# Four graph layers on one core: 16-bit plain products in layer 2, an earlier end of a sum, and the last scaling split

**Trace summary.** The page is one execution under the profiler, slowest core; times in us unless marked ns, Lnnn a source line. Parts: engine busy times, 40 slices in busy tenths (PEclk is TensorE's granted clock), DMA queues, the critical chain, the costliest instruction groups (busy, mean ns, idle before and its releaser), DMA issues.

```text
span 894.6 us, 13952 instructions
## 1 busy us (share of the span) xinstructions
PE 860.7 (96%) x5260; PEld 535.4 (60%) x5260; DVE 586.6 (66%) x1566; ACT 465.3 (52%) x635; POOL 124.5 (14%) x275
## 2 busy tenths in 40 slices
PE   1899999999999999999999999999999999999996
PEld 1779888985445455545545554587455555575565
DVE  5678978779884766766766787666634334465434
ACT  2657556656896958957877788653100000000122
POOL 1001101102000130231122012112200000010222
PEclk9999999999999999999999999999999999999998
DMA  9998676410010010100100100000000000000011
GB/s 318 364 390 301 226 256 249 114 14 30 13 13 1 1 13 1 13 1 1 13 1 1 7 1 0 4 2 1 0 1 1 1 1 1 1 2 1 32 58 65
DMA packets 24205, 56.13 MB, mean 63 GB/s; under 512 B 7757, under 2 KB 17099, under 8 KB 21579
## 3 DMA queue, kind: packets, MB, share of 16 engines
q1 hardware_dynamic: 24138, 55.24, 19.0%
HBM read 51.81 MB, written 3.42 MB: 62 GB/s over the span
## 4 chain that ended last, share of the span: by engine, by line
PE 91%; DVE 4%; issue 2%; DMA 1%; POOL 1%; ACT 0%; ACTq 0%; SPq 0%; POOLq 0%; DVEq 0%
PE sum L818 30%; PE sum L925 24%; PE sum L908 16%; PE sum L1053 8%; PE quad L891 3%; PE quad L893 3%; PE quad L832 2%; PE quad L971 2%; PE quad L990 1%; PE quad L999 1%; DMA x<-in_x_dram 1%; PE quad L796 1%; PE quad L981 1%; PE quad L808 1%; DVE little L1080 1%
## 5 line engine op out<-in xcount | busy, mean ns | idle before, releaser
L925 PE MATMUL sum<-zone,xs 128*128 128x512 f16 (+1 forms) x1092 | 232.0, 364 | 0.6 <-DVE zt L1168 0.6
L818 PE MATMUL sum<-adj_t,xs 128*128 128x256 fp8e4 (+1 forms) x1688 | 228.9, 293 | 0.7 <-DVE adj_t L1229 0.7
L818 PEld LDWEIGHTS sum<-adj_t,xs 128*128 128x128 f16 x1688 | 164.9, 99 | 48.8 <-issue 1.0
L925 PEld LDWEIGHTS sum<-zone,xs 128*128 128x128 f16 x1092 | 106.7, 98 | 113.1 <-DVE zt L1168 1.1
L1395 DVE TENSOR_TENSOR zone<-zone 128x1024 f16<-128x1024 f32 (+1 forms) x91 | 104.4, 1148 | 96.5 <-ACT zone L549 96.5
L908 PE MATMUL sum<-adj_t,xs 128*128 128x512 fp8e4 (+1 forms) x728 | 158.9, 364 | 0.0
L549 ACT ACTIVATE zone<-zone 128x1024 f16<-128x1024 f32 (+1 forms) x91 | 90.2, 991 | 92.7 <-PE sum L925 84.1
L1385 DVE SCALAR_TENSOR_TENSOR zone<-zone,columns,adj_t 128x512 f32<-128x512 f32 (+1 forms) x182 | 120.9, 707 | 0.8 <-issue 0.7
L908 PEld LDWEIGHTS sum<-adj_t,xs 128*128 128x128 f16 x728 | 71.2, 98 | 73.9 <-ACT zt L626 0.2
L483 ACT ACTIVATE zone<-slb,columns 128x512 f32<-128x512 f32 (+1 forms) x182 | 114.7, 678 | 0.3
L388 POOL TENSOR_TENSOR little<-little 128x2 f32<-128x2 f32 x52 | 16.0, 307 | 614.5 <-DVE little L1241 360.9
(11 more groups left out here) (191 smaller groups left out, 862.4 us busy)
## 6 DMA issues: line engine op xcount, KB each, us to landing
zone<-in_adj_dram SPq DMA_DIRECT2D x19, 1663.5 KB, 7.8
adj_t<-in_adj_dram SPq DMA_DIRECT2D x4, 1536.0 KB, 12.8
out_dram<-x SPq DMA_DIRECT2D x6, 512.0 KB, 2.9
x<-in_x_dram SPq DMA_DIRECT2D x2, 1280.0 KB, 7.8
zone<-in_adj_dram SPq DMA_DIRECT2D x2, 832.0 KB, 8.7
zone<-in_adj_dram SPq DMA_DIRECT2D x2, 831.5 KB, 11.9
slb<-sl_rows SPq DMA_DIRECT2D x6, 256.0 KB, 4.6
zone<-in_adj_dram SPq DMA_DIRECT2D x1, 1455.6 KB, 8.3
```

Source lines behind the costliest of these rows:

```text
L818: ins = mm(bank[:, f, 0:width], parts[:, 2 * q + mi, part, f * P:(f + 1) * P], adj_t[:, 2 * q + mi, start:start + width], start=(is_first ...
L925: ins = mm(PA[:, f, 0:width], xs[:, 2 * q + mi, part, f * P:(f + 1) * P], wr[:, g % WRS, wpart, mi, 0:width], start=(q == 0 and mi == 0 an ...
```

**Timings so far.**

| what | value |
|---|---|
| median of 3 runs | 894.59 us |
| the profiled execution: its own time / its span | 896.68 us / 894.6 us |
| granted TensorE clock over the span | 0.995 |
| TensorE (PE) busy | 860.7 us, 96% |
| VectorE (DVE) busy | 586.6 us, 66% |
| ScalarE (ACT) busy | 465.3 us, 52% |
| GpSimd (POOL) busy | 124.5 us, 14% |
| chain of waits: share of PE | 91% |
| plain products L891, 104 instructions | 27.2 us busy |
| weighted products L893, 104 instructions | 26.8 us busy |

**Task.**

```python
def _L1_gnn_ref(x, adj_a, adj_b, W_sa, a_sa, W_gcnb, b_gcnb, Wa, ba, Wb, bb):
    attn_a = sigmoid(concatenate([adj_a @ x, x], axis=1) @ Wa.T + ba)
    attn_b = sigmoid(concatenate([adj_b @ x, x], axis=1) @ Wb.T + bb)
    h = x @ W_sa
    e = where(adj_a != 0, exp(-leaky_relu(s_left[:, None] + s_right[None, :], 0.01)), 0.0)
    x_a = (e / (sum(e, axis=1, keepdims=True) + 1e-05)) @ h
    x_b = adj_b @ (x @ W_gcnb) + b_gcnb
    return sigmoid(attn_a * x_a + attn_b * x_b)

x = layernorm(x + L0(x, adj))
x = layernorm(x + _L1_gnn_ref(x, adj, adj, ...))
x = layernorm(x + L2(x, adj))
x = layernorm(x + L3(x, adj))
```

**Modification.** The plain products of layer 2 take the sum z as a high and a low 16-bit part and the weights as three 16-bit parts, three matmuls for each half of the contraction in place of one 32-bit matmul. The weights are centered, scaled by a power of two and split in chunk 0 (`gate_weights`), after which the tile `wg` takes the spilled output of `degrees`. ScalarE writes z's high part, VectorE its low part (`take_low1`). In chunk 0 the plain steps 10, 11 and 12 run back to back before the weighted steps 10, 11 and 12. At the end GpSimd gives only the inverse deviation for the last two blocks, VectorE subtracts the mean from both, ScalarE scales one and VectorE the other, and the last block is stored first.

```diff
@@ tensor: attention_products, plain steps
-                pe.wait_ge(zt_ready, ZT1 + c + 1)
+                pe.wait_ge(z_low, c + 1)
...
-                    pe.wait_ge(w1_centered, 4)
+                    pe.wait_ge(w1_rest, 3)
...
                     for k in range(2):
-                        mm(quad[:, 2 * b, 0:D + 3], zt[:, k, at:at + P], wg[:, k, :], start=(k == 0), stop=(k == 1))
+                        for i, (part, wpart) in enumerate(((0, 0), (0, 1), (1, 2))):
+                            mm(quad[:, 2 * b, 0:D + 3], z16[:, part, k, at:at + P], w1_parts[:, wpart, k, :],
+                               start=(k == 0 and i == 0), stop=(k == 1 and i == 2))
...
                 if q == 0 and c > 0:
-                    pe.wait_ge(zt_ready, ZT1 + c)
+                    pe.wait_ge(z_low, c)
...
                     for q in range(0, Q):
-                        plain_step(0, q)
+                        if q <= Q - ZLEAD:
+                            plain_step(0, q)
+                        if q == Q - ZLEAD:
+                            for ahead in range(q + 1, Q):
+                                plain_step(0, ahead)
                         weighted_step(0, q)
...
-                        if q == 2:
+                        if q == (2 if c < CH - 1 else 3):
                             attention_products(2 * (c - 1))
@@ tensor: first chunk of layer 3
-                    pe.wait_ge(zt_ready, ZT2)
+                    pe.wait_ge(z_low, CH)
@@ scalar
-                a.activation(zt[:, :, 0:width], PZ[:, :, 0:width], ACT.Copy).then_inc(zt_ready, 1)
+                a.activation(z16[:, 0, :, 0:width], PZ[:, :, 0:width], ACT.Copy, scale=ZS).then_inc(zt_ready, 1)
...
+                    if n == Q - 1:
+                        take_z(0)
                     if n > 0:
                         high(n)
...
+                        if q == 5:
+                            act.wait_ge(s1_made, 7)
+                            a.activation(w1_parts[:, 0, :, 0:D + 2], wg[:, :, 0:D + 2], ACT.Copy,
+                                         scale=s1col[:, 3:4]).then_inc(w1_high, 1)
...
-                    if c > 0 and q == (2 if c == 1 else 1):
+                    if c > 1 and q == 1:
                         take_z(c - 1)
-                    if c > 0 and q == 3:
+                    if c > 0 and q == 2:
                         take_ut(c - 1)
...
+            def scale_centered(n, k):
+
+                act.wait_ge(rstd_done, 4 * HALVES)
+                act.wait_ge(centered, 1)
+                a.activation(x32[:, n, :], x32[:, n, :], ACT.Copy, scale=rstd[:, k:k + 1]).then_inc(x_done, 1)
...
-            scale_pair(HALVES - 1)
+            scale_centered(NB - 2, (HALVES - 1) % 2 * 2)
@@ vector
+            def gate_weights(n):
+                if n == 1:
+                    v.tensor_reduce(s1col[:, 0:1], wg[:, :, 0:D + 2], AX.XY, ALU.max, apply_absolute_value=True).then_inc(s1_made, 1)
+                    v.memset(w1_parts[:, 0, :, D + 2:D + 3], 0.5).then_inc(w1_rest, 1)
+                    v.memset(w1_parts[:, 1, :, D + 2:D + 3], 0.0)
+                if n == 5:
+                    weight_scale(s1col, s1_made, 2, XS * ZS)
+                if n == 6:
+                    dve.wait_ge(w1_high, 1)
+                    v.scalar_tensor_tensor(out=w1_parts[:, 1, :, 0:D + 2], in0=wg[:, :, 0:D + 2], scalar=s1col[:, 3:4],
+                                           in1=w1_parts[:, 0, :, 0:D + 2], op0=ALU.mult, op1=ALU.subtract).then_inc(w1_rest, 1)
+                    dve.wait_ge(w1_rest, 1)
+                    v.tensor_scalar(w1_parts[:, 2, :, :], w1_parts[:, 0, :, :], ZS, None, ALU.mult).then_inc(w1_rest, 1)
+
+            def take_low1(c):
+
+                width = widths(c)
+                dve.wait_ge(zt_ready, ZT1 + c + 1)
+                v.scalar_tensor_tensor(out=z16[:, 1, :, 0:width], in0=z16[:, 0, :, 0:width], scalar=-1.0 / ZS,
+                                       in1=PZ[:, :, 0:width], op0=ALU.mult, op1=ALU.add).then_inc(z_low, 1)
...
             def unit_parts(n):
+                if 1 < c < CH and q == 1:
+                    take_low1(c - 1)
...
+            place = (HALVES - 1) % 2 * 2
+            for b in range(2):
+                dve.wait_ge(mv_done, 4 * NB - 1 + b)
+                v.tensor_scalar(x32[:, NB - 2 + b, :], x32[:, NB - 2 + b, :], mv[:, place + b, 0:1], None,
+                                ALU.subtract).then_inc(centered, 1)
+            dve.wait_ge(centered, 2)
+            dve.wait_ge(rstd_done, 4 * HALVES)
+            v.tensor_scalar(x32[:, NB - 1, :], x32[:, NB - 1, :], rstd[:, place + 1:place + 2], None,
+                            ALU.mult).then_inc(last_scaled, 1)
@@ gpsimd
+                if p < HALVES - 1:
+                    shifted_deviation(3 * HALVES + p, p % 2, pad[:, 0:2])
+                else:
+                    inverse_deviation(3 * HALVES + p, p % 2)
```

More of the change, by code:

```diff
@@ L129, in piece @@
             return ap if len(shape) == 1 else ap.rearrange("p (a b) -> p a b", a=shape[0])
-        s0col, s2col = piece(6), piece(6)
+        s0col, s1col, s2col = piece(6), piece(8), piece(6)
         vcol, kcol, mxc, mxp, bab, scu = piece(4), piece(4), piece(4), piece(3), piece(2), piece(7)
@@ L175, in four_graph_layers @@
         w0_parts = [tile.bitcast(F16).rearrange("p (k d) -> p k d", k=2) for tile in (biasg[:, :], t[:, 1, :], w02[:, 0, 0:D])]
+        w1_parts = spill[:, 0:6 * (D + 3)].bitcast(F16).rearrange("p (j k d) -> p j k d", j=3, k=2)
+        wg_bytes = wg[:, :, :].rearrange("p k d -> p (k d)").bitcast(F8)[:, 0:NP // 2]
         w2_parts = zone[:, 2 * NB * P:2 * NB * P + 6 * (D + 1)].bitcast(F16).rearrange("p (j k d) -> p j k d", j=3, k=2)
@@ L196, in four_graph_layers @@
         zlo_ready, s0_made, s2_made, s_pool = sem("zlo_ready"), sem("s0_made"), sem("s2_made"), sem("s_pool")
+        s1_made, w1_high, w1_rest, z_low, rows_scaled = sem("s1_made"), sem("w1_high"), sem("w1_rest"), sem("z_low"), sem("rows_scaled")
         w0_high, w0_rest, w2_high, w2_rest = sem("w0_high"), sem("w0_rest"), sem("w2_high"), sem("w2_rest")
@@ L215, in four_graph_layers @@
         waits_apart, xab_dots = sem("waits_apart"), sem("xab_dots")
+        last_scaled, centered = sem("last_scaled"), sem("centered")
         block = ctx.enter_context(nc.Block())
@@ L340, in _ @@
                 left_row(c)
-            sp.wait_ge(deg_part, 2 * NB)
+            sp.wait_ge(prod_done, 2 * NB)
             sp.dma_start(b1row, b31.partition_broadcast(P)).then_inc(b1_loaded, 16)
@@ L346, in _ @@
                              x32[:, bass.ds(4 * c, 4), :]).then_inc(out_stored, 16)
-            sp.wait_ge(x_done, 4 * NB)
-            sp.dma_start(out[(NB - 2) * P:(NB - 1) * P, :], x32[:, NB - 2, :]).then_inc(out_stored, 16)
+            sp.wait_ge(last_scaled, 1)
             sp.dma_start(out[(NB - 1) * P:(NB - 1) * P + TAIL_A, :], x32[0:TAIL_A, NB - 1, :]).then_inc(out_stored, 16)
             sp.dma_start(out[(NB - 1) * P + TAIL_A:N, :], x32[TAIL_A:TAIL, NB - 1, :]).then_inc(out_stored, 16)
+            sp.wait_ge(x_done, 4 * NB - 1)
+            sp.dma_start(out[(NB - 2) * P:(NB - 1) * P, :], x32[:, NB - 2, :]).then_inc(out_stored, 16)
             sp.wait_ge(out_stored, 16 * (CH + 2))
@@ L417, in _ @@
             shifted_deviation(HALVES - 1, 0, cshift[:, :])
+            pool.wait_ge(s1_made, 1)
+            g.partition_all_reduce(s1col[:, 1:2], s1col[:, 0:1], P, bass.bass_isa.ReduceOp.max).then_inc(s_pool, 1)
             n = [0]
@@ L429, in degree_roots @@
                 two = slice(2 * p, 2 * p + 2)
-                pool.wait_ge(rows_summed, p + 1)
+                pool.wait_ge(rows_summed, 2 * p + 2)
                 column(g.tensor_scalar(r3[:, two], rowsum[:, two], 1.0, None, ALU.add))
@@ L454, in _ @@
                     pool.wait_ge(x_done, 3 * NB + 2 * p - 2)
-                shifted_deviation(3 * HALVES + p, p % 2, pad[:, 0:2])
+                if p < HALVES - 1:
+                    shifted_deviation(3 * HALVES + p, p % 2, pad[:, 0:2])
+                else:
+                    inverse_deviation(3 * HALVES + p, p % 2)
         @block.scalar
@@ L595, in degrees @@
                 if k == 0:
+                    act.wait_ge(w1_rest, 2)
                     act.wait_ge(adj_padded, 1)
@@ L598, in degrees @@
                 wait(act, deg_part, k)
-                a.activation(spill[:, :], adj_t[:, m, part * (NP // 2):(part + 1) * (NP // 2)],
-                             ACT.Copy, scale=1.0 / EDGE, accum_out=degp[:, part * NB + m:part * NB + m + 1]).then_inc(deg_part, 1)
+                a.activation(wg_bytes, adj_t[:, m, part * (NP // 2):(part + 1) * (NP // 2)],
+                             ACT.Copy, scale=1.0 / EDGE, saturate=False, accum_out=degp[:, part * NB + m:part * NB + m + 1]).then_inc(deg_part, 1)
             def tanh_gates(unit):
@@ L1150, in weight_scale @@
                 link(v.tensor_scalar(col[:, 5:6], col[:, 2:3], 2.0 ** -14 / factor, None, ALU.mult))
```

(24 more changed lines are left out.)

**Effect.** Run time went down by 0.63%.

| | before | after |
|---|---|---|
| median | 894.60 us (894.52 to 894.68) | 889.03 us (888.38 to 890.18) |
| ratio, 95% interval | | 0.9937 [0.9925, 0.9950] |
| the profiled execution: its time / its span | 896.68 / 894.6 us | 890.18 / 888.4 us |
| TensorE busy | 860.7 us | 854.9 us |
| VectorE busy | 586.6 us | 601.7 us |

The kernel is 5.6 us faster, by the medians. The stage ahead of layer 2, where the edits change nothing, differs by up to 2.1 us between executions (the first weighted step starts between 206.64 and 208.71 us in the traces used here), so traces are compared from that step on: 5.7 us.

A forecast was written before the change was run, and what follows sets the result against it. The prediction took TensorE to bound the kernel: from 894.6 us, the products take off 5.7 and the end 1.1, and 0.5 is added for chunk 0 and the hand-overs, giving 888.3 us, range 886.7 to 890.8.

The forecast's parts named there:

- The main step: Layer 2: TensorE is busy practically throughout, so its products' cost and any new waits go straight into the time.
- The products bring 5.7 us: Layer 2 plain products: six 16-bit ones take 0.66 us against 0.88, gaining 0.22 us for each of 26 blocks.
- The end brings 1.1 us: Last two blocks: one scaling on each engine and no shift saves about 0.55 + 0.55 us.
- The low half of z, made by VectorE behind ScalarE's copy, loses at most a few tenths at each later chunk boundary: Later chunk boundaries: 1.73 us of room for a pass of about 1.2 us and two handoffs.
- 0.5 us allowed for chunk 0 and all hand-overs together: Chunk 0: VectorE gets some 3 to 4 us more work against 2.4 us of room; 0.5 us covers this and boundaries.
- the sum of 888.3 us: Whole kernel: 894.6 - 5.7 - 1.1 + 0.5 = 888.3 us.
- its two large terms: Layer 2 products, 5.7 us gained, and the kernel's end, 1.1 us gained.
- The three plain steps brought forward cost nothing: Chunk 0: the three plain steps brought forward cost TensorE nothing.

**Why the prediction was right, and where one of its steps was not.**

The main cause of the measured 5.6 us is the price of the plain products on TensorE, which had practically no idle time in layer 2 (1.5 us of listed waits between 206 and 620 us before). Six 16-bit matmuls hold it for 0.67 us per row block where two 32-bit ones held it for 0.87 to 0.88; 26 row blocks make 5.4 us. With everything of the change but these products the kernel took 892.33 us, 3.3 us more than the changed kernel's 889.03: 5.4 us of gain less the cost of making the parts.

The main step was that TensorE bounds the kernel, so that what its products cost goes straight into the time; it held. Term by term:

- *The products bring 5.7 us.* Right in mechanism and nearly in size: 5.4 us. The prediction took 0.22 us per block, the rows show 0.21.
- *The end brings 1.1 us.* Right: with the new end alone the kernel took 893.41 us against 894.64, and the traces give 1.0 us. The subtraction of the means lies beside GpSimd's work, as forecast.
- *The low half of z, made by VectorE behind ScalarE's copy, loses at most a few tenths at each later chunk boundary.* It costs nothing there: from one chunk to the next the time fell from 63.10 to 62.27 us, just the 0.83 us of four row blocks.
- *0.5 us allowed for chunk 0 and all hand-overs together.* This is the term that was mis-sized: chunk 0 and its hand-over alone cost 2.2 us. The prediction asked how much work VectorE gets, and compared it with VectorE's room. It did not ask what ScalarE waits for. The new weight part (ScalarE's instruction that writes the high 16-bit part of the weights), put ahead of the next high part of the exponentials in ScalarE's queue, waited 5.1 us for the scale from VectorE and GpSimd, at a place where ScalarE had been idle for 2.35 us before; 1.4 us more went to the first degree sum, which waits until VectorE has split the weights. ScalarE was busy for 23.9 of the 25 us from 227 to 252 in the kernel before, so it stayed 5.4 us late, and at the end of chunk 0 its copy of the weighted sum came 1.7 us after TensorE wanted it. VectorE's low half and its centering of the gates lie on the same chain. With the weight part one step later and the first degree sum moved to step 7 the kernel took 887.28 us and the wait was 0.8 us; with VectorE's centering of the gates three steps later it took 888.16 us and the wait was 0.2 us. From the first weighted step on these are 1.3 and 1.6 us less than the changed kernel. So both are parts of the cause; how much they give together was not measured.
- *The last chunk was not looked at.* Before, TensorE lost 1.4 us there, 0.9 us of it waiting, ahead of the products, for VectorE's mix (its last read of their banks). The change moves the first products of that chunk from behind step 2 to behind step 3, and the waits are gone; with step 2 put back in the changed kernel 1.4 us of waits returned and it took 890.23 us. So two misses of +1.7 and -1.4 us nearly cancelled. That the sum of 888.3 us lies only 0.7 us from the measured 889.03 is reasoned in its two large terms and luck in the small ones.
- *The three plain steps brought forward cost nothing.* True: in the kernel with everything but the 16-bit products chunk 0 took 60.89 us from first weighted step to first weighted step, as before. The prediction does not say what they are for. With the plain steps put back between the weighted ones the changed kernel took 895.53 us, no less than the kernel before. TensorE then waited 6.1 us for the low half of z, and the next three plain steps, which began at the lower clock, took 2.4 us more. Without this lead the whole change would have brought nothing.

In the traces one waiting instruction of ScalarE holds a ready one behind it: in the changed kernel the high part whose input was ready by 228.2 us started at 231.60, right behind the held weight part; with the weight part one step later it started at 228.33. The Trainium skill, "TensorE: Matmul & The Clock Gate", section "Architectural detail: the array is 16× 32×32, not 1× 128×128", states that ScalarE's queue is strict FIFO (first in, first out). The trace agrees.

Two 32-bit matmuls of 259 columns took 0.88 us and six 16-bit ones 0.67 us, 0.111 us each, so one 32-bit matmul costs about as much as four 16-bit ones, and three in its place save a quarter. The Trainium skill, "FP8 and Floating Point Precision", section "TensorE Precision Notes", says that true 32-bit products take four passes through the array. The trace agrees: 0.88 us over eight passes is 0.110 us each.

**What to carry to other kernels.**

Where TensorE is never idle, making a 32-bit product of three 16-bit ones gains about a quarter of its time (0.21 of 0.88 us for a row block here), and the gain is the number of products times that. It is kept only if the extra pass that makes the low part has a place ahead of the next use of the bank. Before adding an instruction that waits to an engine that fills a ring of buffers for another, look at what stands behind it in the queue and at how much idle time the engine has left to catch up: here 5 us of hold in the middle of a full stretch showed as a wait of TensorE 40 us later. Look at narrow chunks too, where the same step count gives the other engines half the time.

**What the runs showed of the hardware.**

With the plain steps of chunk 0 put back between the weighted ones, one idle stretch of 6.1 us, up to 268.99, brought TensorE's granted clock to 0.50; it was 0.78 in the stretch from 273 to 275 us and 1.00 again from 275 on. The loss by it was 2.4 us, so this wait cost 1.4 times its length. The wait of 1.7 us in the changed kernel left the granted clock at 1.00. The Trainium skill, "TensorE: Matmul & The Clock Gate", section "What's actually happening", gives two levels, 1.2 GHz after idleness and 2.4 GHz under load. The trace agrees: 0.50 after the idle stretch, 1.00 in the busy ones.

ScalarE's pass over 1664 8-bit values with a sum took 1575 ns both with 16-bit output (before) and with 8-bit output (after), so the narrower spill, which made room for the weight parts, was free.
